# A four-layer graph network: the nine-row product's place in the order, and weighted inputs summed on TensorE

### What is the reference?

```python
def _L0_gnn_ref(inputs, relation, g_w, g_b, weight, bias):
    w_j, w_i, w_r = g_w[:d], g_w[d:2 * d], g_w[2 * d]
    sj = inputs @ w_j
    si = inputs @ w_i
    res = si[:, :, None] + sj[:, None, :] + relation[None] * w_r + g_b
    agg = jnp.einsum('bij,bjd->bid', res, inputs)
    return agg @ weight + bias

x = _layernorm(x + _L0_gnn_ref(x, adj, ...))
x = _layernorm(x + _L1_gnn_ref(x, adj, ...))     # attention, masked by adj > 0
x = _layernorm(x + _L2_gnn_ref(x, adj, adj, ...))  # Chebyshev hops
x = _layernorm(x + _L3_gnn_ref(x, adj, adj, ...))  # diffusion hops
```

### What was edited?

Five things are altered in the first layer.

- In the last two pairs `weighted_inputs` multiplies `x` itself (eight tiles for each of the two graphs) with the columns of `sj`, in 16 products a pair, which the trace counts as 32 records; GpSimd weighs nothing for these pairs. Before, it multiplied two tiles a graph that GpSimd had weighed and added down.
- The nine-row products stand in groups: four, two and two in the first pair, and five, two and one in the others.
- `factors` is gone from VectorE. ScalarE copies the `si` columns out of PSUM and adds the halves of the inputs' sum; VectorE subtracts the rounded `si` from `si` in six small pieces, one behind each group of values.
- `weighted_inputs` stands one row block earlier, with a row block between it and `other_factor`.
- The maxima of the last two pairs are cut anew around the row blocks' additions, the transposes of `adj` in the first pair are grouped, and one normalization on ScalarE stands two steps later.

Left out below are the declarations, the renumbering of the ring's units, which follows TensorE's order, and the place of one small copy.

```diff
...
@@ -362,7 +365,7 @@
         order = [kinds[:u + 1].count(kinds[u]) for u in range(len(kinds))]
 
 
-        PARTS = (1, 1, 2, 2)
+        WEIGHED = 2
 
 
         HOP_TILES = {0: (3, 4), 1: (5, 6), 2: (7,), 4: (8, 9), 5: (10, 11), 6: (12, 13), 7: (14, 15)}
...
@@ -632,7 +634,7 @@
 
             def turn_factors(p):
 
-                pe.wait_ge(fac_made, p + 1)
+                pe.wait_ge(freed["d"], order[place["v", p, S - 1, 2]])
                 if p > 0:
                     pe.wait_ge(fac_done, p)
                 for g in range(3):
@@ -643,11 +645,16 @@
 
             def weighted_inputs(p):
 
-                pe.wait_ge(z_ready, p + 1)
-                for s in range(S):
-                    for n in range(PARTS[p]):
-                        last = nc.tensor.matmul(att[:, 0, s:s + 1], weighted(p)[:, s, n, :], h_ext[:, 0, 0, D:D + 1],
-                                                start=(n == 0), stop=(n == PARTS[p] - 1))
+                if p < WEIGHED:
+                    pe.wait_ge(z_ready, p + 1)
+                    for s in range(S):
+                        last = nc.tensor.matmul(att[:, 0, s:s + 1], weighted(p)[:, s, 0, :], h_ext[:, 0, 0, D:D + 1],
+                                                start=True, stop=True)
+                else:
+                    for s in range(S):
+                        for n in range(NB):
+                            last = nc.tensor.matmul(att[:, 0, s:s + 1], pair_of(p)[:, n, s, :], s_j[:, n, s, :],
+                                                    start=(n == 0), stop=(n == NB - 1))
                 last.then_inc(u_ready, 1)
 
             def other_factor(p):
@@ -864,43 +871,49 @@
             turn_factors(0)
             relation_hop(0, 1)
             weighted_inputs(0)
+            relation_hop(0, 2)
             other_factor(0)
-            relation_hop(0, 2)
-            for ib in range(3):
+            relation_hop(0, 3)
+            for ib in range(4):
                 rank_one(0, ib)
             pe.wait_ge(att_in, 48)
             ready(nc.tensor.transpose(ring[:, bank("wt"), 0:P], w1[:, 0:D], ident[:]), "wt")
             transposes_adj(4)
-            for ib in range(3, NB):
-                relation_hop(0, ib)
-                rank_one(0, ib)
-                if ib == 3:
-                    pe.wait_ge(wt_done, 1)
-                    ready(nc.tensor.matmul(ring[:, bank("wsd"), 0:2], att_w_t, a_sd[:], start=True, stop=True), "wsd")
-                if ib < 6:
-                    transposes_adj(ib + 2)
-                if ib == 5:
-                    transposes_x(1, 0)
+            transposes_adj(5)
+            relation_hop(0, 4)
+            relation_hop(0, 5)
+            rank_one(0, 4)
+            rank_one(0, 5)
+            pe.wait_ge(wt_done, 1)
+            ready(nc.tensor.matmul(ring[:, bank("wsd"), 0:2], att_w_t, a_sd[:], start=True, stop=True), "wsd")
+            transposes_adj(6)
+            transposes_adj(7)
+            transposes_x(1, 0)
+            relation_hop(0, 6)
+            relation_hop(0, 7)
+            rank_one(0, 6)
+            rank_one(0, 7)
             transposes_x(1, 1)
             for p in range(1, PAIRS):
                 values(p)
                 if p > 1:
                     turn_dst(S * p - S - 1)
-                for ib in range(4):
-                    relation_hop(p, ib)
-                    if ib == 1:
-                        turn_factors(p)
+                relation_hop(p, 0)
+                relation_hop(p, 1)
+                turn_factors(p)
+                relation_hop(p, 2)
                 weighted_inputs(p)
+                relation_hop(p, 3)
                 other_factor(p)
                 relation_hop(p, 4)
                 for ib in range(5):
                     rank_one(p, ib)
-                relation_hop(p, 5)
-                rank_one(p, 5)
                 if p == PAIRS - 1:
                     turn_shift(1)
                 turn(p - 1, 0)
+                relation_hop(p, 5)
                 relation_hop(p, 6)
+                rank_one(p, 5)
                 rank_one(p, 6)
                 if p == 1:
                     pe.wait_ge(wsd_done, 1)
@@ -985,19 +998,30 @@
             def copy_x(p, s):
                 if p == 1 and s == 0:
                     act.wait_ge(mask_made, NB // 2 + 2)
-                if p > 0 and s == 0:
-                    act.wait_ge(lhs_begun, p)
                 for half in range(2):
                     u = place["x", p, s, half]
                     act.wait_ge(unit_ready, u + 1)
                     nc.scalar.activation(x_t0(p)[:, s, half * HALF:(half + 1) * HALF], ring[:, u % RING, :], ACT.Copy,
                                          accum_out=x_sum[:, s, half:half + 1]).then_inc(freed["a"], 1)
+                act.wait_ge(freed["a"], order[place["x", p, s, 1]])
+                if p > 0:
+                    act.wait_ge(sum_ready, p)
+                else:
+                    act.wait_ge(prepared, 1)
+                nc.scalar.activation(lhs_rows[:, s, :, :, s], x_sum[:, s, 0:1].unsqueeze(1).broadcast_to([P, 3, 3]),
+                                     ACT.Identity, bias=x_sum[:, s, 1:2]).then_inc(lhs_begun, 1)
 
             def value_high(p, batches=range(S)):
+                if p > 0:
+                    act.wait_ge(fac_turned, p)
+                else:
+                    act.wait_ge(prepared, 1)
                 for s in batches:
                     for g, (b0, n) in enumerate(GROUPS):
                         u = place["v", p, s, g]
                         act.wait_ge(unit_ready, u + 1)
+                        nc.scalar.activation(fac_nr[:, b0:b0 + n, s:s + 7:6],
+                                             v_view(u % RING, n)[:, :, D:D + 1].broadcast_to([P, n, 2]), ACT.Copy)
                         nc.scalar.activation(v_hi[:, b0:b0 + n, s, :], v_view(u % RING, n)[:, :, 0:D], ACT.Copy,
                                              scale=w_r[:, 0:1]).then_inc(v_hi_done, 1)
 
...
@@ -1197,10 +1221,10 @@
                     block_high(0)
                     copy_shift(1)
                 copy_turn(p - 1, 0)
-                norm0(p, 0)
                 copy_heads(p - 1, 0)
                 if p + 1 < PAIRS:
                     copy_x(p + 1, 0)
+                norm0(p, 0)
                 copy_dst(S * p - S)
                 copy_turn(p - 1, 1)
                 if p + 1 < PAIRS:
@@ -1308,7 +1332,9 @@
                         nc.vector.scalar_tensor_tensor(
                             out=v_lo[:, b0:b0 + n, s, :], in0=src[:, :, 0:D], scalar=w_r[:, 0:1],
                             in1=v_hi[:, b0:b0 + n, s, :].bitcast(F32), op0=ALU.mult, op1=ALU.subtract)
-                        nc.vector.tensor_copy(s_ij[:, b0:b0 + n, s, :], src[:, :, D:D + 2]).then_inc(freed["d"], 1)
+                        nc.vector.tensor_copy(s_j[:, b0:b0 + n, s, :], src[:, :, D + 1:D + 2])
+                        nc.vector.tensor_tensor(fac_nr[:, b0:b0 + n, 3 + s:4 + s], src[:, :, D:D + 1],
+                                                fac_n[:, b0:b0 + n, s:s + 1], ALU.subtract).then_inc(freed["d"], 1)
 
             def mask_plain(n):
                 dve.wait_ge(adj_in[n], 16)
@@ -1325,29 +1351,10 @@
                 nc.vector.tensor_scalar(mask_t[:, jb, :], at_hi[:, jb, :].bitcast(F32), 0.0, None,
                                         ALU.is_le).then_inc(mask_t_made, 1)
 
-            def factors(p):
-
-                s_i = s_ij[:, :, :, 0]
-                dve.wait_ge(freed["d"], order[place["v", p, S - 1, 2]])
-                if p == 0:
-                    dve.wait_ge(prepared, 1)
-                else:
-                    dve.wait_ge(fac_turned, p)
-                link(nc.vector.tensor_copy(fac_nr[:, :, 0:2], s_i))
-                nc.vector.tensor_tensor(fac_nr[:, :, 3:5], s_i, fac_n[:, :, 0:2], ALU.subtract)
-                nc.vector.tensor_copy(fac_nr[:, :, 6:8], fac_n[:, :, 0:2]).then_inc(fac_made, 1)
-                dve.wait_ge(freed["a"], order[place["x", p, S - 1, 1]])
-                if p > 0:
-                    dve.wait_ge(sum_ready, p)
-                for s in range(S):
-                    half = [x_sum[:, s, k:k + 1].unsqueeze(1).broadcast_to([P, 3, 3]) for k in range(2)]
-                    last = nc.vector.tensor_tensor(lhs_rows[:, s, :, :, s], half[0], half[1], ALU.add)
-                last.then_inc(lhs_begun, 1)
-
             def row_factors(p):
 
                 dve.wait_ge(mix_in, 32)
-                dve.wait_ge(lhs_begun, p + 1)
+                dve.wait_ge(lhs_begun, S * p + S)
                 dve.wait_ge(u_ready, p + 1)
                 for s in range(S):
                     last = nc.vector.scalar_tensor_tensor(
@@ -1553,27 +1560,35 @@
 
             dve.wait_ge(w_r_in, 16)
             value_low(0)
-            factors(0)
             for ib in range(4):
                 at_low(ib)
             for n in range(3):
                 mask_plain(n)
             row_factors(0)
             other_factor(0)
```

(69 more changed lines are left out.)

### Where does the old version spend its time?

One profiled execution on the slowest core, in us unless ns is written; L12 is line 12 of the kernel. 1 busy time (PEld: TensorE's weight loads), 2 busy tenths in 40 slices (PEclk: granted clock), 3 DMA queues, 4 the chain that ended last, 5 costly groups with the idle time before them and its releaser, 6 DMA issues.

```text
span 864.4 us, 14752 instructions
## 1 busy us (share of the span) xinstructions
PE 840.1 (97%) x5983; PEld 781.5 (90%) x5983; DVE 567.1 (66%) x1390; ACT 290.2 (34%) x601; POOL 186.6 (22%) x247
## 2 busy tenths in 40 slices
PE   7999999899999999999999999999999999999996
PEld 6999988889888889999999999999988888888885
DVE  4578599988999976787687768651533344335555
ACT  4252625254252342525442544342123233210000
POOL 5145426141242530231023102210110000002222
PEclk9999999999999999999999999999999999999999
DMA  7532323055676796100210000000940000490123
GB/s 265 134 113 99 147 98 148 26 203 187 207 258 220 245 314 176 49 25 2 74 50 25 2 1 2 22 2 1 270 121 0 1 1 1 121 250 19 31 68 97
DMA packets 80563, 88.08 MB, mean 102 GB/s; under 512 B 3728, under 2 KB 68304, under 8 KB 79472
## 3 DMA queue, kind: packets, MB, share of 16 engines
q1 hardware_dynamic: 70144, 53.32, 20.9%
q0 software_dynamic: 9632, 33.69, 11.1%
q10 hardware_dynamic: 720, 0.13, 0.1%
HBM read 54.53 MB, written 32.60 MB: 101 GB/s over the span
## 4 chain that ended last, share of the span: by engine, by line
PE 70%; DVE 21%; ACT 4%; issue 2%; DMA 1%; POOL 0%; POOLq 0%; DVEq 0%; SPq 0%; ACTq 0%
PE ring L777 16%; PE ring L801 10%; PE ring L838 9%; PE att L726 9%; PE ring L675 9%; DVE r_plain L1412 4%; DVE r_plain L1415 4%; DVE unwanted_plain L1393 3%; PE ring L746 3%; PE ring L740 3%; PE ring L824 2%; PE ring L813 2%; PE ring L702 1%; DVE xq L1428 1%; ACT r_plain L1074 1%
## 5 line engine op out<-in xcount | busy, mean ns | idle before, releaser
L777 PE MATMUL ring<-r,at_hi 128*128 128x256 f32 x1024 | 191.4, 287 | 0.0
L777 PEld LDWEIGHTS ring<-r,at_hi 128*128 128x128 f32 x1024 | 158.4, 191 | 0.0
L777 PE MATMUL ring<-r,at_lo 128*128 128x256 f32 x512 | 144.5, 282 | 0.0
L726 PE MATMUL att<-h_ext_plain,r_plain 128*128 128x129 f32 x1024 | 122.5, 276 | 3.1 <-ACT r_plain L1074 2.8
L726 PEld LDWEIGHTS att<-h_ext_plain,r_plain 128*128 128x128 f32 x1024 | 118.3, 192 | 5.0 <-ACT r_plain L1074 4.6
L1074 ACT ACTIVATE r_plain<-r_plain,e_d 128x1024 f32<-128x1024 f32 x64 | 73.4, 1150 | 100.7 <-DVE r_plain L1415 100.7
L675 PE MATMUL ring<-r,at_hi 128*128 128x256 f32 x512 | 97.7, 292 | 5.0 <-DVE xq L1368 3.5
L777 PEld LDWEIGHTS ring<-r,at_lo 128*128 128x128 f32 x512 | 97.5, 190 | 0.0
L1713 POOL TENSOR_TENSOR neg_m<-mv,minus_t 128x8 f32<-128x8 f32 x24 | 13.3, 554 | 353.9 <-DVE mv L1442 171.8
L675 PEld LDWEIGHTS ring<-r,at_hi 128*128 128x128 f32 x512 | 81.6, 196 | 6.6 <-DVE xq L1368 4.2
L1393 DVE CUSTOM_DVE_ANT_0 unwanted_plain<-r_plain 128x1024 bf16<-128x1024 bf16 x64 | 84.4, 1319 | 1.2
(11 more groups left out here) (167 smaller groups left out, 1442.8 us busy)
## 6 DMA issues: line engine op xcount, KB each, us to landing
r_plain<-shift_row SPq DMA_DIRECT2D x8, 1024.0 KB, 5.2
plain_kept<-r POOLq DMA_DIRECT2D x16, 512.0 KB, 4.8
square_kept<-r POOLq DMA_DIRECT2D x32, 256.0 KB, 4.2
r_plain<-in_adj_dram SPq DMA_DIRECT2D x8, 512.0 KB, 9.0
transposed_kept<-at_hi POOLq DMA_DIRECT2D x8, 512.0 KB, 4.6
transposed_kept<-at_lo POOLq DMA_DIRECT2D x8, 512.0 KB, 5.0
r_plain<-dst_row SPq DMA_DIRECT2D x8, 512.0 KB, 4.5
r_plain<-in_adj_dram POOLq DMA_DIRECT2D x8, 512.0 KB, 5.6
```

The costliest lines, as they stand in the source:

```text
L726: last = nc.tensor.matmul(att[:, k0, k * (D + 1):(k + 1) * (D + 1)], pt(g)[:, (b0 + k) * P:(b0 + k + 1) * P], h_ext[:, b % S, jb, :], star ...
L777: nc.tensor.matmul(ring[:, b, 0:S * D], a[:, jb, ib * P:(ib + 1) * P], z(hop, lo)[:, jb, :], start=(jb == 0 and n == 0), stop=False)
```

### How long did it take before?

| | |
|---|---|
| time, median of 3 runs | 865.94 us (863.29 to 868.28) |
| the profiled execution | 866.22 us, span 864.4 us |
| granted TensorE clock, mean | 0.992 |
| PE busy | 840.1 us (97%) |
| DVE busy | 567.1 us (66%) |
| ACT busy | 290.2 us (34%) |
| POOL busy | 186.6 us (22%) |
| chain that ended last, by engine | PE 70%, DVE 21%, ACT 4%, issue 2% |

### What did the forecast say?

TensorE was taken to bound the stage. Records added (4.8 us) and slower later pairs (1.5 us), less gains of 3.0, 2.4, 0.9 and 1.2 us, gave -1.2 us, so 864.5 us; range 860 to 870 us.

### Did it help?

The kernel now needs 1.3% more time.

The changed kernel takes 876.48 us (median of four runs, 876.02 to 878.02); the kernel before took 865.86 us beside it. The ratio is 1.0126, with a 95% interval of 1.0094 to 1.0158.

The account below looks back on a forecast made before the run.

Parts of the forecast that it names:

- hiding the wait ahead of the other factor: Ahead of the other factor, waits of 1.1 us would be hidden by the row block between, 0.9 us net gain.
- no long wait for GpSimd: At the weighted sums, TensorE had no wait of length for GpSimd, so what GpSimd saves lies off the path.
- the 24 added records of a pair: In each of the last two pairs, 24 more records at 0.10 us cost TensorE 2.4 us, 4.8 us together.
- The gain at the start: In the first pair, TensorE's 3.81 us idle before VectorE freed the transposes' banks would shrink, giving back 3.0 us.
- the strongest way to end slower: If VectorE's small pieces cost 0.11 us an element or more, later pairs start 1.5 us late each: 871 us.
- a gain of 2.4 us: The row block's wait for VectorE's additions, 3.5 us in all, 2.5 us in the last pair, should lose 2.4 us.
- six groups fewer: Grouping the nine-row products on TensorE leaves six groups fewer, at about 0.2 us each, a gain of 1.2 us.
- The slower start of the later pairs: Subtraction pieces lengthen VectorE's step ahead of each later pair's first row block: about 0.5 us a pair, 1.5 us lost.

### Why was the prediction wrong?

I had forecast 864.5 us, within 860 to 870 us, by a sum of gains and losses on TensorE that came to -1.2 us (from 865.9 us that is 864.7 us). The kernel took 876.48 us, 10.6 us more than the kernel before. The sum put two things at nothing: the wait for GpSimd that the earlier place of the weighted sum makes, and TensorE's lower clock behind waits and behind one-column records.

**The main cause.** The change does two things, each of which costs the kernel about 1% by itself, and which overlap. It sums over `x` on TensorE in 32 records of one column for each of the last two pairs, and it places the weighted sums one row block earlier. With GpSimd weighing again and the sums put back behind the fourth row block, the rest of the change is level with the kernel before (865.01 us against 865.71 us, ratio 0.999). With the sums over `x` alone put back on top of that, the ratio is 1.0091; with the early place alone, 1.0118; with both, the change itself, 1.0126 (whose interval overlaps that of 1.0091). They don't add because both are paid at the same spot of the third and fourth pairs: there TensorE either runs the 32 records or waits 3.3 and 1.4 us for GpSimd. In the second pair, where GpSimd still weighs, only the place costs.

Level doesn't mean without effect. With both causes undone, in one trace each, the start was 4.5 us shorter than in the kernel before and the fourth pair 2.2 us shorter, but the second pair was 3.2 us longer (42.44 against 39.25 us) and the third 2.9 us longer (44.62 against 41.74 us). GpSimd still came 1.5 us late in the second pair, and the wait of 2.4 us for VectorE's additions stood in the third.

**The step that failed first: hiding the wait ahead of the other factor.** I took the earlier place of the sum as a gain of 0.9 us, since a row block then covers VectorE's step, and wrote that TensorE had no long wait for GpSimd. It had none because GpSimd had finished 1.2 us before TensorE asked. In the second pair of the kernel before, GpSimd's adding down ended at 71.34 us and the sum began at 72.55 us. A row block takes 2.9 us, so an earlier place by one block had to run into it, by 1.7 us even if nothing else moved. The pair then began 4.4 us sooner and GpSimd was done only 1.7 us sooner (69.67 us against 71.34 us), which adds 2.7 us. The trace of the changed kernel shows the whole, a wait of 4.3 us, and behind it a row block at the lower clock, 5.22 us in place of 2.86 us. These are 6.7 of the second pair's 7.1 us. With that pair's sum alone put back the wait was 1.5 us and the pair took 42.62 us in place of 46.31 us.

**The lower clock was left out of the sum.** I priced the 24 added records of a pair at 0.10 us each, 4.8 us for both pairs. They took 0.11 us each, so that part was nearly right: 3.47 us for 32 records in the third pair and 3.82 us in the fourth, where the last of them ran at the lower clock, against 0.80 us for eight. The part missing is what the records do to the row block behind them. With the sums over `x` behind the fourth row block, that block took 3.99 and 3.80 us in place of 2.87 us, and the two pairs took 7.6 us more than with GpSimd weighing, where the records account for 5.4 us. Written 64 columns wide, the same 32 records took 3.52 us and the row block behind them 2.92 us, with the granted clock at 1.00 there. Over all traces of the changed order and of the sums alone, the clock fell behind nine of ten sums of one-column records and behind neither of the two wide ones. The Trainium skill, page "TensorE: Matmul & The Clock Gate", section "What's actually happening", puts it so: "the default state is throttled, and activity releases the throttle". The trace agrees, and shows it without an idle gap too: in the fourth pair of the changed kernel TensorE ran records without a pause and the clock fell all the same.

The price of a wait stood in the trace of the kernel before. Its granted clock was 0.5 around the first row block of the first pair, behind TensorE's wait of 3.81 us, and around the sixth of the fourth pair, behind a wait of 2.51 us. These blocks took 3.99 and 4.44 us in place of 2.87 us:

```profile
22.32 3.99 PE ring L675 x24
...
161.75 4.44 PE ring L675 x24
```

**The gain at the start was real, for another reason than the one I read.** I gave the start 3.0 us; it got 4.4 us (21.98 to 17.59 us). What I held to be the strongest way to end slower did not come: I had divided VectorE's 1.79 us for 16 elements into 0.11 us an element, and feared as much for each small piece. It is no price of an element. Side by side in the trace of the kernel before, in the second pair, GpSimd's two multiplications and VectorE's small steps:

```profile
61.72 3.81 POOL L1792 TENSOR_TENSOR r_plain<-xq,s_ij 128x1024 f32<-128x1024 f32 x2 [2.29 <-DVE s_ij L1311]
```

```profile
61.88 1.80 DVE L1337 TENSOR_TENSOR fac_n<-s_ij,fac_n 128x16 fp32r<-128x16 f32 x1
63.59 0.16 DVE L1338 CAST fac_n<-fac_n 128x16 fp32r<-128x16 f32 x1
63.67 1.96 DVE L1344 TENSOR_TENSOR lhs<-x_sum 128x9 f32<-128x9 f32 x2
65.55 8.17 DVE L1325 TENSOR_SCALAR r_plain<-at_hi 128x1024 uint8<-128x1024 f32 x7
```

The 1.80 us end at 63.68 us, as the first of GpSimd's multiplications (1.9 us each) ends; the additions at L1344 end with the second. So the small steps with both inputs in SBUF spend most of their time held up by GpSimd's instruction. The kernel before with only the sums of the last two pairs moved to TensorE shows it: in the third pair, where GpSimd weighs nothing, the same steps took 0.19 and 0.24 us.

```profile
100.24 0.19 DVE L1342 TENSOR_TENSOR fac_n<-s_ij,fac_n 128x16 fp32r<-128x16 f32 x1
100.34 0.17 DVE L1343 CAST fac_n<-fac_n 128x16 fp32r<-128x16 f32 x1
100.42 0.24 DVE L1349 TENSOR_TENSOR lhs<-x_sum 128x9 f32<-128x9 f32 x2
```

After the change the six pieces of the subtraction, with one input from PSUM, take 0.15 us each, three of them in the second pair while a GpSimd instruction of 1.67 us ran. The Trainium skill, page "SBUF — State Buffer", section "Who interferes with whom", says that a VectorE instruction with two inputs in SBUF contends with a GpSimd instruction that reads SBUF, and that the shared pair of ports is an exclusive lock. These rows agree.

**VectorE's relief was GpSimd's delay.** In the changed kernel VectorE goes to its masks at once, ahead of GpSimd's multiplications:

```profile
57.19 4.29 DVE L1351 TENSOR_SCALAR r_plain<-at_hi 128x1024 uint8<-128x1024 f32 x7
```

```profile
57.35 7.76 POOL L1811 TENSOR_TENSOR r_plain<-xq,s_j 128x1024 f32<-128x1024 f32 x2 [1.70 <-DVE fac_n L1336]
65.19 4.48 POOL L1816 TENSOR_TENSOR r_plain<-r_plain 128x1024 f32<-128x1024 f32 x3
```

Seven masks take 4.29 us where they took 8.17 us, and the two multiplications 7.76 us where they took 3.81 us: the first of them alone took 5.89 us and ended 1.8 us behind the last mask. In the kernel before, three of the masks had each ended shortly behind one of GpSimd's additions, at 2.88, 1.78 and 1.23 us in place of 0.68 us. The Trainium skill, page "SBUF — State Buffer", section "Who interferes with whom", names VectorE's operations of the masks' kind (`tensor_scalar`) among those that can take the shared pair when their operands allow it, and says that issue order decides who is held up; the rows agree. GpSimd began 4.4 us sooner than before and was done only 1.7 us sooner (69.67 us against 71.34 us). In the same way the third pair's weighing took 11.3 us in the new order with GpSimd at work, against 8.6 us before. I had asked what the removed steps cost VectorE, and not what VectorE does instead and whom that holds up.

**The waits for VectorE's additions moved.** I forecast a gain of 2.4 us, most of it from the last pair's maxima, which stood ahead of the additions. The wait of 2.51 us there did fall to 0.56 us, but one of 2.45 us arose in the third pair, with shorter ones elsewhere, and TensorE's waits for these additions rose from 3.5 to 5.5 us in all. In the third pair, grouped, the products of the sixth and seventh row blocks end together, and VectorE spends 3.9 us on statistics and maxima between their additions, while the transposes of `x` need the second bank. With the two blocks apart again that wait was 0.5 us, and the time did not change (a ratio of 1.0132 against 1.0126 of the change itself, and 0.9988 against 0.9990 with the two causes undone). Of the six groups fewer for which I gave 1.2 us, the three in the last three pairs thus brought nothing in sum; those in the first pair weren't tried alone. The slower start of the later pairs, for which I had set 1.5 us, came about as forecast: the waits on the values went from 1.9 us to 3.2 us over three pairs, 1.3 us more.

**What stays open.** In the profile of the changed kernel the clock fell behind the fourth pair's sum and not behind the third's; in four other kernels with narrow sums it fell behind both. One profile each can't tell how often it does. Why the second and third pairs stay about 3 us longer each with both causes undone was not taken apart. Wide records with the sums behind the fourth row block weren't tried.

### What carries over to other kernels?

Before a consumer is moved forward, look up when its producer ended, not only whether the consumer waited: no wait with a slack of 1.2 us is a wait as soon as the move is larger. Price small matmuls, and waits, with the row block behind them: both brought TensorE's clock down here, the matmuls without any idle time, and the trace before a change shows what a block behind a wait takes. And where a tiny step of VectorE takes as long as an instruction of GpSimd beside it, it is most likely held up by it, and taking it away frees VectorE to hold up GpSimd in turn.

### What did the runs show of the hardware?

- 32 records of one column, 3.5 us of unbroken work, were followed by a granted clock of 0.5 in nine of ten cases, and mostly by a row block of 3.80 to 5.33 us in place of 2.87 us. The same records 64 columns wide took 3.52 us and were followed by a block of 2.92 us in both cases.
- Behind waits of 2.51, 3.81 and 4.3 us a row block took 4.44, 3.99 and 5.22 us, with a granted clock of 0.5.
- A VectorE step on 16 elements with both inputs in SBUF took 1.80 us beside a GpSimd multiplication of 1.91 us and 0.19 us without it; pieces of it with an input from PSUM took 0.15 us, beside a GpSimd instruction too. Seven masks took 4.29 us when they stood ahead of GpSimd's multiplications and 8.17 us when they stood behind them, among its additions; GpSimd's two multiplications took 7.76 us in the first case and 3.81 us in the second.
